# Projections fed into a recurrence slot by slot, pieces moved beside a layer norm, and a new order on VectorE

### Which function is being tuned?

```python
def block(x, cond):                      # x [64, 64, 512], cond [64, 512], f32
    h = cond                             # GRU over 64 time steps
    for t in range(64):
        i_r, i_z, i_n = split(x[:, t] @ W_ih + b_ih)
        h_r, h_z, h_n = split(h @ W_hh + b_hh)
        r, z = sigmoid(i_r + h_r), sigmoid(i_z + h_z)
        h = (1 - z) * tanh(i_n + r * h_n) + z * h
        hs[:, t] = h
    x = x + hs
    shift1, scale1, gate1, shift2, scale2, gate2 = split(cond @ ada_w + ada_b)
    x1 = ln(x) * (1 + scale1) + shift1
    q, k, v = split(x1 @ qkv_w + qkv_b)  # 16 heads of 128
    y = x + gate1 * (attention(q, k, v) @ out_w + out_b)
    y2 = ln(y) * (1 + scale2) + shift2
    return x + y + gate2 * (gelu(y2 @ ffn_w1 + ffn_b1) @ ffn_w2 + ffn_b2)
```

### What does the change do?

- The room beside a recurrence step is counted in half chunks. From step 29, eight projections are done for time steps 0 to 15 as chunks of 128 columns (up to four a step), interleaved with four ada parts, and from step 41 for time steps 16 to 31. Four more follow as whole chunks to step 58. So 12 projections of time steps 0 to 31 lie in the recurrence, four (8 parts) behind it. Each of the eight has its weights loaded twice and two evictions.
- Four ada parts move from the recurrence to the last slot's layer norm, two after "scale", two after "low".
- DVE: the transpose of b's candidate rows comes after a's state, and no longer before it.
- The first Q of a group and the first F1 wait for the rounded high part of the normed tokens; the low part is awaited ahead of the third group of products.
- The variance product is issued in four strips of 32 columns for all tiles, and no longer for three slots only.

```diff
@@ -31,14 +31,15 @@
 SEEDED = 6 * QUARTER
 EARLY = T // 2
 FIRST_CONV = 4
-IN_STRIPS = 9
+IN_STRIPS = 12
+BY_SLOT = 8
 
 PACE = {"mean": 0, "mean_here": 1, "center": 1, "square": 2, "scale": 3, "var": 3, "var_here": 4, "rstd": 4, "spread": 5,
         "spread_here": 6, "norm": 7, "shift": 8, "high": 9, "low": 10}
 UNITS = ("G", "A", "Q", "K", "V", "O", "F1", "F2")
 BY_ACT = ("G", "Q", "K", "F1")
 
-ALL, FIRST, LATE = range(3)
+ALL, FIRST, LATE, SLOT_A, SLOT_B = range(5)
 
 
 def completed(st):
@@ -98,41 +99,41 @@
     early = [(what, q, i, FIRST) for q in range(2) for i in range(4) for what in "QK"]
     sides = {s: [] for s in range(T)}
 
-    room = {s: 2 for s in range(1, T)}
+    room = {s: 4 for s in range(1, T)}
     for slot in range(T // SLOT - 1):
         for stage, n in PACE.items():
             s = SLOT * (slot + 1) + n
             sides[s].append(("ln", slot, stage))
-            room[s] -= {"mean": 2, "var": 1, "spread": 1}.get(stage, 0)
+            room[s] -= {"mean": 4, "var": 2, "spread": 1}.get(stage, 0)
 
     def in_chunks(u):
         return [("chunk", u, k) for k in range(KC)]
 
     def place_from(s, parts):
         for part in parts:
-            while not room[s]:
+            n = 1 if part[1][-1] in (SLOT_A, SLOT_B) and part[0] == "chunk" and part[1][0] != "G" else 2
+            while room[s] < n:
                 s += 1
             sides[s].append(part)
-            room[s] -= 1
+            room[s] -= n
 
     late = [chunk for c in range(3 * KC) for chunk in in_chunks(("G", 1, c))]
     ada = [("part", ("A", i), n) for i in range(6) for n in range(2)]
+    by_slot = {t: [in_chunks(u[:3] + (t,)) for u in early[:BY_SLOT]] for t in (SLOT_A, SLOT_B)}
     place_from(1, late[:8] + ada[0:2] + late[8:24] + ada[2:4] + late[24:])
-    for s, part in zip([s for s in range(EARLY - 3, T) if room[s] > 1], ada[4:]):
-        place_from(s, [part])
-    place_from(EARLY + PACE["shift"] + 1, [chunk for u in early[:IN_STRIPS] for chunk in in_chunks(u)])
+    first_a = SLOT + PACE["shift"] + 1
+    for n, i in enumerate(range(0, BY_SLOT, 2)):
+        place_from(first_a, by_slot[SLOT_A][i] + by_slot[SLOT_A][i + 1] + ada[4 + n:5 + n])
+    place_from(EARLY + PACE["shift"] + 1, [chunk for u in by_slot[SLOT_B] for chunk in u]
+               + [chunk for u in early[BY_SLOT:IN_STRIPS] for chunk in in_chunks(u)])
     last = T // SLOT - 1
     early_parts = [("part", u, n) for u in early[IN_STRIPS:] for n in range(2)]
 
-    beside_last = {"mean": 1, "center": 3, "rstd": 3, "shift": 4}
-    before_last = 2
-    after, early_parts = early_parts[:before_last], early_parts[before_last:]
+    beside_last = {"mean": early_parts[2:4], "scale": ada[8:10], "var": early_parts[4:6], "spread": early_parts[6:], "low": ada[10:]}
+    after = early_parts[:2]
     for stage in PACE:
         after.append(("ln", last, stage))
-        n = beside_last.get(stage, 0)
-        after += early_parts[:n]
-        del early_parts[:n]
-    after += early_parts
+        after += beside_last.get(stage, [])
 
     def scores(q):
 
@@ -432,7 +433,7 @@
             return adaT[:, 3 + i, :, 2 * n:2 * n + 2].unsqueeze(3).broadcast_to([P, KC, 2, T])
 
         def width(tokens):
-            return TOK if tokens == ALL else TOK // 2
+            return {ALL: TOK, FIRST: TOK // 2, LATE: TOK // 2}.get(tokens, SLOT * SEQ)
 
         def token_slice(tokens):
 
@@ -449,6 +450,8 @@
         def step_view(t, tokens):
 
             t = t if len(t.shape) == 3 else t.rearrange("p (b t) -> p b t", b=SEQ)
+            if tokens in (SLOT_A, SLOT_B):
+                return t[:, :, (tokens - SLOT_A) * SLOT:(tokens - SLOT_A + 1) * SLOT]
             return t if tokens == ALL else t[:, :, (tokens - 1) * EARLY:tokens * EARLY]
 
         def unit_view(b, tokens):
@@ -497,7 +500,7 @@
                     e.tensor_tensor(ln_like(sq, m), c, c, ALU.mult).then_inc(s_ln["square"], 1)
             elif stage == "scale":
                 eng.wait_ge(s_ln["square"], n + 1)
-                eng.wait_ge(s_ada, 4 if m < T // SLOT - 1 else 12)
+                eng.wait_ge(s_ada, 4 if m < T // SLOT else 12)
                 e.tensor_tensor(c, c, ln_ada(1, m), ALU.mult).then_inc(s_ln["scaled"], 1)
             elif stage == "norm":
                 eng.wait_ge(s_ln["scaled"], n + 1)
@@ -566,6 +569,7 @@
                 if ld == ("piece", behind_gru):
 
                     sp.wait_ge(s_xr, T)
+                    sp.wait_ge(s_unit, done(("A", 5)))
                     for q in range(2):
                         sp.dma_start(v_bias[q][:], v_b[q].partition_broadcast(P)).then_inc(s_v_bias[q], 16)
 
@@ -822,6 +826,9 @@
                     dve.wait_ge(s_gate[x2], s + 1)
                     rows = ps_gates[s // ROWS % 2][:, x2].rearrange("p (k c) -> p k c", c=QUARTER)
                     nc.vector.transpose(turned[x2][:], rows[:, 0:4]).then_inc(s_turned[x2], 1)
+
+                def turn_n():
+                    rows = ps_gates[s // ROWS % 2][:, x2].rearrange("p (k c) -> p k c", c=QUARTER)
                     nc.vector.transpose(hn_in[x2][:, :, :, 0].rearrange("p c k -> p k c"), rows[:, 4:6]).then_inc(s_hn[x2], 1)
 
                 def candidate():
@@ -848,7 +855,7 @@
                     nc.vector.tensor_tensor_scan(flat(h[(s + 1) % ROWS][:, x2, rows_of(s + 1)]), flat(omz[x2][:]), flat(n_zh[x2][:]), 0.0,
                                                  ALU.mult, ALU.add).then_inc(s_h[x2], 1)
 
-                return turn, candidate, keep, state
+                return turn, turn_n, candidate, keep, state
 
             gated = 0
             for st in whole:
@@ -859,7 +866,7 @@
                         seed_hn(0)
                         seed(0)
                     a, b = half(0, s), half(1, s)
-                    for step in (*a[:3], b[0], a[3], *b[1:]):
+                    for step in (*a[:4], b[0], a[4], *b[1:]):
                         step()
                     if s % ROWS == 0 and s + ROWS < T:
                         seed_hn(s // ROWS + 1)
@@ -1017,16 +1024,25 @@
                             pe.wait_ge(s_x_lo, 2)
                     products(u, lambda a, b, k: (weight(a, k), (x_hi, x_lo)[b][:, k, :]), bank(u)[:, 0:EARLY * SEQ], low_w, low_x, part)
                 elif what in ("Q", "K"):
+                    slots_in = (T if u[3] != FIRST else EARLY) // SLOT
                     if what == "Q" and u[2] == 0:
-
-                        pe.wait_ge(s_ln["low"], (T if u[3] != FIRST else EARLY) // SLOT)
-                    products(u, lambda a, b, k: (weight(a, k), step_view(xn[b][:, k], u[3])), unit_view(bank(u), u[3]), low_w, nothing, part)
+                        pe.wait_ge(s_ln["high"], slots_in)
+
+                    def low_x():
+                        if what == "Q" and u[2] == 0:
+                            pe.wait_ge(s_ln["low"], slots_in)
+                    products(u, lambda a, b, k: (weight(a, k), step_view(xn[b][:, k], u[3])), unit_view(bank(u), u[3]), low_w, low_x, part)
                 elif what == "F1":
                     tokens = u[3]
+                    tiles_in = T // SLOT + 2 * tokens
                     if u[2] == 0 and tokens != ALL:
-                        pe.wait_ge(s_ln["low"], 6 if tokens == FIRST else 8)
+                        pe.wait_ge(s_ln["high"], tiles_in)
+
+                    def low_x():
+                        if u[2] == 0 and tokens != ALL:
+                            pe.wait_ge(s_ln["low"], tiles_in)
                     products(u, lambda a, b, k: (weight(a, k), xn[b][:, k].rearrange("p b t -> p (b t)")[:, token_slice(tokens)]),
-                             bank(u)[:, 0:width(tokens)], low_w, nothing, part)
+                             bank(u)[:, 0:width(tokens)], low_w, low_x, part)
                 elif what == "V":
                     i = u[2]
                     products(u, lambda a, b, k: (xn[b][:, k, 2 * i:2 * i + 2, :].rearrange("p b t -> p (b t)"),
@@ -1063,12 +1079,13 @@
                             pe.wait_ge(s_x[2], 16)
                 else:
                     weights, s, value = raw_of(("unit", u))
-                    x_chunk = x_first[:, k].rearrange("p b t -> p (b t)")
+                    x_chunk = step_view(x_first[:, k], ALL if u[3] == FIRST else u[3])
                     if k == 0:
                         pe.wait_ge(s, value)
-                        pe.wait_ge(s_ln["shifted"], EARLY // SLOT)
+                        pe.wait_ge(s_ln["shifted"], 1 if u[3] == SLOT_A else EARLY // SLOT)
+                to = bank(u)[:, 0:EARLY * SEQ] if what == "G" else unit_view(bank(u), u[3])
                 for j in range(4):
-                    last = nc.tensor.matmul(bank(u)[j * QUARTER:(j + 1) * QUARTER, 0:EARLY * SEQ],
+                    last = nc.tensor.matmul(to[j * QUARTER:(j + 1) * QUARTER],
                                             weights[:, k * P + j * QUARTER:k * P + (j + 1) * QUARTER], x_chunk,
                                             start=(k == 0), stop=(k == KC - 1))
```

(5 more changed lines are left out.)

### What did one profiled run look like?

How to read it: one execution, slowest core, us unless ns; L and a number is a source line. 1 busy time by engine, 2 the same in 40 slices (tenths; PEclk the granted TensorE clock), 3 DMA queues, 4 the chain that set the end, 5 groups by cost and what they waited for, 6 DMA issues and landing times.

```text
span 547.1 us, 18644 instructions; the slowest of 8 cores (543.4 to 547.1 us)
## 1 busy us (share of the span) xinstructions
PE 531.7 (97%) x7716; PEld 463.6 (85%) x7716; DVE 319.9 (58%) x1003; ACT 252.2 (46%) x824; POOL 58.7 (11%) x118
## 2 busy tenths in 40 slices
PE   7979999999999999998999999999999999999997
PEld 7958888888887888887999988888888999998886
DVE  5436667667777766665246764275246687775224
ACT  4635555555444555555443643434344138565210
POOL 1000001110021001100000000000001571000051
PEclk9989999999999999999999999999999999999999
DMA  7950314001443221010053334322431202260002
GB/s 186 305 170 6 116 41 119 4 23 41 158 119 99 79 63 41 27 38 22 1 155 86 110 120 151 97 59 80 114 98 24 74 2 79 84 187 1 0 2 77
DMA packets 24485, 44.53 MB, mean 81 GB/s; under 512 B 3664, under 2 KB 4944, under 8 KB 24400
## 3 DMA queue, kind: packets, MB, share of 16 engines
q1 hardware_dynamic: 24400, 43.33, 26.3%
HBM read 42.27 MB, written 1.05 MB: 79 GB/s over the span
## 4 chain that ended last, share of the span: by engine, by line
PE 51%; DVE 1%; issue 1%; ACT 0%; POOL 0%; DVEq 0%; POOLq 0%
PE ps_u L973 45%; PE ps_gates_odd L1160 2%; PE ps_gates_even L1131 1%; PE ps_ln L1131 1%; PE ps_gates_even L1141 1%; PE ps_gates_odd L1098 1%; DVE normed_lo L512 0%; PE ps_ln L1186 0%; PE ps_gates_odd L1186 0%; PE ps_ln L1193 0%; PE ps_gates_odd L1193 0%; DVE ps_u L920 0%; DVE y L923 0%; PE ps_gates_even L1193 0%; PE ps_gates_even L1186 0%
## 5 line engine op out<-in xcount | busy, mean ns | idle before, releaser
L872 DVE TENSOR_TENSOR w_lo<-raw,w_hi 128x512 fp32r<-128x512 f32 x96 | 66.1, 697 | 54.4 <-ACT w_hi L696 53.3
L1098 PE MATMUL ps_gates_even<-whh,h 128*32 128x192 f32 x2048 | 92.6, 332 | 4.9 <-DMA whh<-in_whh 2.5
L1098 PE MATMUL ps_gates_odd<-whh,h 128*32 128x192 f32 x2048 | 90.7, 329 | 3.3 <-DVE h L848 3.3
L1098 PEld LDWEIGHTS ps_gates_even<-whh,h 128*32 128x32 f32 x2048 | 76.8, 138 | 18.3 <-DVE h L848 11.3
L1098 PEld LDWEIGHTS ps_gates_odd<-whh,h 128*32 128x32 f32 x2048 | 77.0, 138 | 15.6 <-DVE h L848 12.8
L677 ACT ACTIVATE rz<-rz_turned 128x32 f32<-128x32 f32 x128 | 30.4, 238 | 100.2 <-DVE rz_turned L824 92.7
L696 ACT CAST w_hi<-raw 128x512 fp32r<-128x512 f32 x96 | 57.6, 617 | 8.8 <-PE ps_u L973 8.8
L973 PE MATMUL ps_u<-normed_hi,w_hi 128*128 128x256 f32 (+1 forms) x252 | 51.8, 328 | 0.7 <-DVE normed_lo L512 0.5
L973 PE MATMUL ps_u<-normed_hi,w_lo 128*128 128x256 f32 (+1 forms) x252 | 50.9, 323 | 0.0
L973 PE MATMUL ps_u<-normed_lo,w_hi 128*128 128x256 f32 (+1 forms) x252 | 50.7, 323 | 0.0
L607 POOL TENSOR_TENSOR residual<-xT,h 128x32 f32<-128x32 f32 x64 | 22.4, 351 | 211.8 <-DVE h L848 211.8
(11 more groups left out here) (150 smaller groups left out, 782.5 us busy)
## 6 DMA issues: line engine op xcount, KB each, us to landing
raw<-in_w SPq DMA_DIRECT2D x32, 256.0 KB, 2.7
raw<-in_ada SPq DMA_DIRECT2D x24, 256.0 KB, 3.5
raw<-in_wq SPq DMA_DIRECT2D x21, 256.0 KB, 2.8
raw<-in_wk SPq DMA_DIRECT2D x20, 256.0 KB, 2.8
raw<-in_wv SPq DMA_DIRECT2D x16, 256.0 KB, 2.6
raw<-in_wo SPq DMA_DIRECT2D x16, 256.0 KB, 2.9
wih<-in_wih SPq DMA_DIRECT2D x12, 256.0 KB, 7.0
whh<-in_whh SPq DMA_DIRECT2D x4, 768.0 KB, 13.5
```

What stands on the lines that cost most here:

```text
L872: nc.vector.tensor_tensor(piece(w)[1][:], src, piece(w)[0][:].bitcast(F32), ALU.subtract).then_inc(s_w_lo, 1)
L1098: last = nc.tensor.matmul(ps_gates[s // ROWS % 2][j * QUARTER:(j + 1) * QUARTER, x2], h[s % ROWS][:, k // 2, :, k % 2, 1], whh[:, k, j, x2 ...
```

### How long did it take before?

| | |
|---|---|
| Time, three runs | 550.4 us median (549.06 to 597.88) |
| Profiled execution | 548.87 us, span 547.1 us (core 6) |
| Busy in the span | PE 531.7 us, DVE 319.9, ACT 252.2, POOL 58.7 |
| Granted PE clock | 0.996 to 1.000 on the eight cores |
| h written first, last (L848, starts) | 33.0 us, 256.2 us |
| Parts begin on PE after the last step | 254.91 us |
| First projection of the later time steps begins | 268.17 us |
| PE busy from 300 to 545 us | 243.64 of 245 us |
| Two parts (12 products 128x256) in a row on PE, 261.52 to 262.94 | 1.42 us |

### Did it help?

New time over old: 1.0032, so close to no change.

The changed kernel takes 550.58 us against 548.48 us (medians of 20 runs each, by turns). The ratio is 1.0032 (95% interval 1.0019 to 1.0045); it leaves out the few runs of either kernel in which some cores had a lower mean clock, up to 627.73 us. Its profiled execution took 550.13 us; the span is 548.3 us on core 4, the slowest, and 546.9 and 547.5 us as the medians of the two dies, where they were 544.0 and 544.6.

A forecast was written before the change was run, and what follows sets the result against it. It took recurrence steps as bound at 3.51 us with or without filler, and PE as hardly resting afterwards. Savings of 3.1 + 1.8 + 0.3 + 1.5 = 6.7 us from about 550 gave 543.5 us, range 540 to 548 (8 in 10).

The forecast's parts named there:

- The first later projection comes 3.1 us sooner: Behind the recurrence: less PE work brings the first later projection 3.1 us sooner than 13.3 us; then the norm's chain binds.
- Full steps keep their length: In the recurrence: four half chunks have the columns of two whole ones, so work in formerly empty steps is free.
- The new order on VectorE brings 1.5 us: In the recurrence: a's state starts 0.13 us sooner, saving 0.02 to 0.03 us a step, 1.5 us in all.
- The circle through b: In the recurrence: with b's candidate about 0.14 us later, this circle binds a step at about 3.47 us.
- The rival, b's later candidate: In the recurrence: b's state arrives last, 63 steps grow 0.15 us each (9.5 us), time near 553 us; no separate chance.
- The second layer norm saves 1.8 us and the split wait 0.3: Second layer norm: four tiles save 0.45 us each, 1.8 us, PE over 99% busy; split wait at F1 about 0.3 us.

### Why was the prediction wrong?

The forecast was 543.5 us, 540 to 548; the kernel takes 550.58 us, 0.3 per cent more than before, above the range. The main cause: behind the recurrence ScalarE evicts a whole projection (copies its sums out of PSUM) before it copies out the mean, the variance and the spread of the last slot's layer norm, and so the norm's chain waits for work that PE does after the product it needs. PE (TensorE) idles 4.95 us there in three waits, and on seven of the eight cores the granted clock falls to the lower level (1.2 GHz, half of 2.4) for a few microseconds, which costs another 0.8 to 1.7 us. With nothing changed but ScalarE's order (copies first; PE's order and work the same) the kernel took 545.01 us, 0.9911 of the kernel before (0.9893 to 0.9930), where the changed kernel is at 1.0032.

- **"The first later projection comes 3.1 us sooner": the step that failed.** The prediction added up PE's work between the last recurrence step and the first projection of the later time steps, and took the layer norm's own chain to be no longer than that work. The projection came 2.2 us later: 15.55 us after the last step where it was 13.32 (medians of cores). The sum was close as PE work (three projections less, four ada parts more, a cheaper variance; PE pays 1.42 us for a projection of 12 products, as from 259.29 to 260.71 before, core 6), for with the copies first it came at 10.53 us, 2.8 us sooner. What was missed is that the plan is one list for all engines. A projection placed between "mean" and "mean_here" costs PE only its 1.4 us, but on ScalarE its eviction stands ahead of the copy. Before, one part of a projection stood there, which has no eviction, and nothing at the variance and the spread; now a whole projection stands at each of the three. The mean copy of core 4 started at 259.53, behind an eviction that had waited 1.46 us, 2 us after PE was past the mean product. The Trainium skill (PSUM — Partial Sum Buffer, section "Engine vs sequencer instructions") says that ScalarE's queue is strictly first in, first out; the trace agrees.
- **Nothing was forecast for the clock.** On core 1 the granted clock was 1.00 until 262, 0.50 (the lower level) from 265 to 271, and 1.00 again from 272. Before it fell, PE had idled 1.18 and 1.77 us with 2 us of products between. Four products took 1.05 us at the lower level and 0.64 us after it. Up to the first V projection core 4, whose clock did not fall there, took 27.1 us and the seven other cores 27.9 to 28.8. With the copies first the clock stayed at 1.00 there on all eight cores. The Trainium skill (TensorE: Matmul & The Clock Gate, section "What's actually happening") says that the gate lowers the clock according to how busy PE has been recently; that fits, but core 4 kept its clock through waits of 1.18, 1.78 and 1.99 us, and no run here shows what set it apart.
- **"Full steps keep their length": right for nearly all, wrong for a few.** Four half chunks fit like two whole ones (3.47 us a step). But the weights of eight projections are fetched twice, and the four tiles of an ada product between them take four of a ring of six buffers. The weights of the third projection for time steps 0 to 15 can be fetched only when the buffer of the projection one step earlier is free, and PE waited for it in step 31: 2.04 us on core 4, where the load took 4.9 us to land and PE went on 0.1 us after. The clock then fell to 0.70 over the next step, and the two steps together took 3.9 us more than two others. On six of the other cores step 31 was 0.3 to 1.3 us longer than 3.47. With the copies first and the two parts of each ada product in one step, that wait was gone on every core. But a 0.5 us delay on VectorE in step 32 took its place, and the time was 545.58 us in place of 545.01, the same within its interval.
- **"The new order on VectorE brings 1.5 us": right in kind, too small.** Alone in the kernel before it gave 546.47 us, 0.9939 (0.9918 to 0.9960), with the recurrence 2.8 us shorter. The circle through b, from one state of that half to the next, was put at 3.47 us; empty steps took 3.42 us. In the changed kernel only 0.8 us are left, the long steps being the part of the difference that the traces show. The rival, b's later candidate as a loss of 9.5 us, did not happen.
- **"The second layer norm saves 1.8 us and the split wait 0.3": a third of it came.** Two tiles' variance in strips took 0.7 us of PE in place of 1.8, so the four save about 2.2 us. From the norm's start to the end core 4 gained 0.6 us (112.75 to 112.16; 0.8 us by the medians of cores). PE now waits 0.29 us for a square on ScalarE and 0.40, 0.21 and 0.21 us for VectorE's y, 1.1 us in all, where it waited 0.2 us before. The traces do not account for the rest.

By stretches, from the second step on: -0.8 in the recurrence, +3.7 from the parts to V, -0.6 in the rest, +2.3 us in all, near the 2.1 us between the medians of the times. With the copies first the stretch from the parts to V is 22.1 us, 6.5 us less than in the changed kernel and 2.8 less than before. Even so the stretches of that kernel add up to about 4.7 us gained (1.2, 2.8 and 0.6 to 0.8), where the forecast had 6.7: had ScalarE's order been right, the gain would still have been a little smaller than forecast.

Still open: how much of the 2 us between the recurrence with VectorE's order alone (218.4) and the changed one (220.4) belongs to the fetches and how much to the added evictions and loads; no run had the slot by slot work without either.

### What carries over to other kernels?

When one plan orders all engines, a piece of filler work costs each engine something at its place. Put a filler that ends with an eviction behind the copy that carries the critical chain forward, on the engine that does both, even where it makes no difference to PE. Several PE waits of 1 to 2 us close together came with a lower clock on seven of eight cores here, so a chain that just fails to be covered can cost more than its idle time.

### What did the runs show of the hardware that was not expected?

- The clock fell on seven cores though no single wait behind the recurrence was longer than 1.99 us. Up to the first V projection these cores took 0.8 to 1.7 us more than the one that kept its clock through the same waits.
- A fetch of 256 KB on core 4 was issued at 136.90 and landed 4.9 us later, where the median of such loads was about 3 us; PE, waiting for it, went on at 141.91. On core 0 the same fetch landed after 2.9 us, and step 31, with the same columns, took 3.65 us in place of 5.87. So the fetch, and not the number of columns, made this step long.
